# Row statistics taken in earlier blocks and the result stored in four parts

### What does this kernel compute?

```python
def norm(x):                                   # ahead of every mixer and feed-forward part
    return (x - mean(x, -1)) / sqrt(var(x, -1) + 1e-5)

# second graph network (layer 1): two rounds of edge attention, each with two batch norms, then
x_out = layernorm(x_rounds) * ln_g + ln_b      # statistics of each token's row

# last feed-forward part (layer 3), weights quantised
out = x + (silu(xn @ Wg.T) * (xn @ Wu.T)) @ Wd.T
```

### Which lines change?

Three things change. The turn of the adjacency matrix also takes `bn_stats` of the 16 input tiles, on VectorE behind the degrees, and the first norm only aggregates. In the second graph network ScalarE copies the turned tiles out of the banks in place of VectorE, VectorE takes `bn_stats` of each copied tile in the same block, and the `moments_stage` behind it only aggregates. The third down product of the last part stores its result four tiles at a time, each time its four additions are done, and the block that stored everything is gone.

```diff
             if trip_store:
+                made = k.lo if halves else k.valued
                 with sp.Fori(0, trips) as i:
-                    sp.wait_ge(k.lo.sem, i * width + k.lo.count(RING + width))
+                    sp.wait_ge(made.sem, i * width + made.count(RING + width))
                     for dst, src in trip_store(i):
                         sp.dma_start(dst, src).then_inc(k.aux2.sem, 16)
...
 def layer3_ffn(k):
...
+    def results(i):
+        return [(k.result.rearrange("(t p) d -> p t d", p=P)[:, bass.ts(i, RING), :], k.x[:, bass.ts(i, RING), :])]
...
-                          needs="chunk")
+                          needs="chunk", trip_store=results if part == 2 else None)
...
             dve.reciprocal(k.rdegree[:, :], k.rdegree[:, :]).then_inc(k.step.sem, 1)
+            for t in range(T):
+                dve.bn_stats(k.moments[:, t, :], k.x[:, t, :]).then_inc(k.stat.sem, 1)
...
-    moments_stage(k, t32, EPS, row_loads(k, "L1_gnn_ln_g", "L1_gnn_ln_b"))
+    moments_stage(k, t32, EPS, row_loads(k, "L1_gnn_ln_g", "L1_gnn_ln_b"), tiles=0)
...
+        @block.scalar
+        def _(act):
+            for t in range(T):
+                act.wait_ge(k.full.sem, k.full.count(t + 1))
+                act.activation(dst[:, t, :], k.bank[t % RING], ACT.Copy).then_inc(k.valued.sem, 1)
+
         @block.vector
         def _(dve):
             for t in range(T):
-                dve.wait_ge(k.full.sem, k.full.count(t + 1))
-                dve.tensor_copy(dst[:, t, :], k.bank[t % RING]).then_inc(k.valued.sem, 1)
+                dve.wait_ge(k.valued.sem, k.valued.count(RING + t + 1))
+                dve.bn_stats(k.moments[:, t, :], dst[:, t, :]).then_inc(k.stat.sem, 1)
...
-STATS_TAKEN = {"L0_gnn": 0, "L0_ffn": 0, "L1_ffn": 0, "L2_mix": 0, "L2_ffn": 1, "L3_gnn": 0}
+STATS_TAKEN = {"graph": 0, "L0_gnn": 0, "L0_ffn": 0, "L1_ffn": 0, "L2_mix": 0, "L2_ffn": 1, "L3_gnn": 0}
...
-        with nc.Block() as block:
-
-            @block.sync
-            def _(sp):
-                sp.dma_start(out.rearrange("(t p) d -> p t d", p=P), k.x[:, :, :]).then_inc(k.loaded.sem, 16)
-                sp.wait_ge(k.loaded.sem, k.loaded.count(16))
```

More of the change, by code:

```diff
@@ L1924, in layer3_ffn @@
     xn, gate, hidden = k.F(0), k.F32v(1), k.F(2)
+    def results(i):
+        return [(k.result.rearrange("(t p) d -> p t d", p=P)[:, bass.ts(i, RING), :], k.x[:, bass.ts(i, RING), :])]
     with joined(k):
-        for n in (4, 4, 3):
+        for part, n in enumerate((4, 4, 3)):
             wg = use_weight(k)
@@ L2698, in _ @@
             sp.wait_ge(k.loaded.sem, k.loaded.count(16))
-    done(k, full=T * NC, valued=T * NC, step=T + 2, loaded=16, aux=16 * T)
+    done(k, full=T * NC, valued=T * NC, step=T + 2, stat=T, loaded=16, aux=16 * T)
 def graph_stages(k):
@@ L3283, in _ @@
             for t in range(T):
-                dve.wait_ge(k.full.sem, k.full.count(t + 1))
-                dve.tensor_copy(dst[:, t, :], k.bank[t % RING]).then_inc(k.valued.sem, 1)
-    done(k, full=T, valued=T)
+                dve.wait_ge(k.valued.sem, k.valued.count(RING + t + 1))
+                dve.bn_stats(k.moments[:, t, :], dst[:, t, :]).then_inc(k.stat.sem, 1)
+    done(k, full=T, valued=T, stat=T)
 def weights_of(part):
@@ L3339, in build @@
         k = Core(ctx, nc, ins)
+        k.result = out
         quantized = lambda n: None if not n.startswith("L3_ffn") else "before" if n == "L3_ffn_gate0" else "by trips"
```

### What did one profiled run look like?

One profiled execution on the slowest core, in us unless ns is written; L12 is line 12 of the kernel. 1 busy time (PEld: TensorE's weight loads), 2 busy tenths in 40 slices (PEclk: granted clock), 3 DMA queues, 4 the chain that ended last, 5 costly groups with the idle time before them and its releaser, 6 DMA issues. The chain is left out here.

```text
span 6524.6 us, 111093 instructions
## 1 busy us (share of the span) xinstructions
PE 5311.9 (81%) x31740; PEld 2831.7 (43%) x32297; DVE 4029.2 (62%) x6494; ACT 1988.1 (30%) x3450; POOL 1852.6 (28%) x1466
## 2 busy tenths in 40 slices
PE   8979599988797879986787999376879876958898
PEld 3444244444342246652324665143434664423343
DVE  7864711344347978884697888755373666463665
ACT  0142111122220058852004886202222443220221
POOL 0013212000024347743434774201313420230110
PEclk9978699988999989998998999688889998979899
DMA  1030111111113135411413452103020001201101
GB/s 38 0 152 33 56 53 48 52 50 58 45 70 102 42 81 121 107 42 52 121 47 74 107 120 50 37 13 131 13 87 24 1 0 54 74 35 58 39 18 36
DMA packets 364161, 382.25 MB, mean 59 GB/s; under 512 B 197776, under 2 KB 262992, under 8 KB 363008
## 3 DMA queue, kind: packets, MB, share of 16 engines
q1 hardware_dynamic: 364032, 380.69, 19.9%
HBM read 292.35 MB, written 79.89 MB: 57 GB/s over the span
## 5 line engine op out<-in xcount | busy, mean ns | idle before, releaser
L313 PE MATMUL banks<-weights,store 128*128 128x512 bf16 (+3 forms) x6958 | 1405.1, 356 | 158.9 <-PEq L741 36.5
L313 PE MATMUL banks<-store 128*128 128x512 bf16 (+3 forms) x5260 | 1034.6, 344 | 235.1 <-DVE moments L2785 118.8
L313 PE MATMUL banks<-store,weights 128*128 (+1 forms) x4269 | 980.1, 388 | 146.0 <-PEq L3138 78.4
L313 PEld LDWEIGHTS banks<-weights,store 128*128 (+1 forms) x7080 | 687.7, 101 | 859.2 <-issue 233.2
L525 POOL TENSOR_TENSOR store<-tmp,store 128x512 f32 (+2 forms) x412 | 467.0, 1138 | 2028.4 <-ACT store L501 1613.2
L313 PEld LDWEIGHTS banks<-store 128*128 128x128 bf16 (+2 forms) x5344 | 440.4, 99 | 803.9 <-DVE moments L2785 239.2
L3036 ACT ACTIVATE banks<-banks 128x512 f32<-128x512 f32 x1024 | 594.4, 584 | 517.4 <-PE banks L2992 516.9
L313 PEld LDWEIGHTS banks<-store,weights 128*128 128x128 bf16 x4368 | 433.3, 100 | 692.9 <-issue 184.8
L2785 DVE CUSTOM_DVE_ANT_0 store<-banks,store 128x2048 bf16<-128x2048 f32 x256 | 574.9, 2289 | 51.4 <-POOL store L2804 18.1
L2930 POOL TENSOR_TENSOR store<-store 128x512 bf16<-128x512 f32 x384 | 439.9, 1159 | 254.2 <-ACT store L3047 254.1
L3017 PE MATMUL banks<-store 128*128 128x129 bf16 x3072 | 374.1, 222 | 54.1 <-POOL store L2930 53.9
(11 more groups left out here) (374 smaller groups left out, 7095.9 us busy)
## 6 DMA issues: line engine op xcount, KB each, us to landing
store<-k_dram SPq DMA_DIRECT2D x192, 256.0 KB
store<-at_dram SPq DMA_DIRECT2D x80, 512.0 KB, 4.9
store<-xn_dram SPq DMA_DIRECT2D x9, 4096.0 KB
xn_dram<-tmp SPq DMA_DIRECT2D x128, 256.0 KB, 2.0
store<-v_dram SPq DMA_DIRECT2D x64, 512.0 KB
store<-a_dram SPq DMA_DIRECT2D x48, 512.0 KB, 4.8
store<-q_dram SPq DMA_DIRECT2D x96, 128.0 KB, 2.9
store<-q_dram SPq DMA_DIRECT2D x192, 64.0 KB
```

Source lines behind the costliest of these rows:

```text
L313: last = pe.matmul(out, stationary, moving, start=start and n == 0, stop=stop and n == len(pairs) - 1, skip_group_check=True)
```

### What were the times without the change?

| | |
|---|---|
| median of 3 runs | 6525.64 us (6510.72 to 6526.22) |
| the profiled execution | 6526.43 us, span 6524.6 us |
| TensorE busy | 5311.9 us (81%) |
| VectorE busy | 4029.2 us (62%) |
| ScalarE busy | 1988.1 us (30%) |
| mean granted TensorE clock | 0.912 of full speed |

### What happened to the run time?

Run time stayed within half a per cent, down by 0.38%.

| | before | after |
|---|---|---|
| median of 6 runs | 6524.72 us (6510.72 to 6526.22) | 6495.97 us (6492.04 to 6500.47) |
| ratio, 95% interval | | 0.9962 [0.9949, 0.9975] |
| span of the profiled execution | 6524.6 us | 6494.6 us |
| mean granted TensorE clock, profiled execution | 0.912 | 0.915 |

The ratio times the time before is 24.8 us less (16 to 33 us); the medians lie 28.75 us apart and the two profiled spans 30.0 us.

What follows compares the result with a forecast made beforehand. Stages meet at barriers, so each place is bound by the engine or transfer its barrier waits for. Gains of 9.6 + 8.4 + 8.6 = 26.6 us off 6525.6 us gave 6499 us, range 6484 to 6516 us.

Steps and rivals of the forecast that it cites:

- the forecast's mechanism: In the three places touched, time is set by the engine or transfer the barrier waits for; gain 26.6 us.
- Entry: At the entry, sixteen row statistics behind the reciprocal end near 389.2 us, ahead of ScalarE; all 9.59 us leave the path.
- Turn in the second network: Second graph network: 9.6 us of statistics leave, less 0.7 us trailing and 0.5 us for row loads; gain 8.4 us.
- forecast 0.7: In the second network's turn, statistics trail ScalarE's copies by one tile, about 0.7 us.
- the allowance of 0.5 us for the two row loads: Second graph network: row loads run beside only the aggregation and the root; 0.5 us allowed for what may show.
- End: Final store: 12.85 us for 4096 KB shrinks to an estimated 4.2 us for the last 1024 KB; gain 8.6 us.
- a line through a transfer of 256 KB and the 4 MB store: Final store: 256 KB lands in 2.0 us, each further 256 KB takes 0.72 us, so the last 1024 KB 4.2 us.
- The way to a slower kernel: TensorE, with less rest, granted 0.905 for 0.912 over 5311.9 busy us: adds 41 us, about 6540 us; chance of slower 0.05.

### Why was the prediction right, and which term was off?

The main cause of the shorter time is that three pieces of serial time left the path: VectorE's row statistics behind two barriers, and most of the final store. By the trace they are 24.6 us: 9.47 us at the entry, 6.81 us in the second graph network and 8.29 us at the end. Each piece, put into the kernel alone, gave its length in the trace (9.49, 6.75 and 8.28 us) and a faster kernel (6514.1, 6515.1 and 6515.76 us, beside 6525.24 us). The forecast was 26.6 us less and 6499 us; measured were 6495.97 us and a ratio that stands for 24.8 us less, 16 to 33. The three places alone would give about 6501 us. That the median came out under the forecast, although the places gave 2.0 us less than forecast, is not the forecast's mechanism but luck; point 5 has what is known of it.

1. **Entry: 9.6 us forecast, 9.47 measured.** The sixteen statistics were to fit behind the degrees while ScalarE was still copying. They ended at 389.36 us against its 390.38 us, and the first norm then began with its 1.17 us aggregation. They had more room than that: the block also waited for the last store of the turned matrix, and the view of transfers from 385 to 394 us has its bytes moving until 392.6 us. The same work taken twice behind the barrier lengthened the entry by 9.78 us, so this place is worth what VectorE does in it.

2. **Turn in the second network: 8.4 us forecast, 6.81 measured. This is the term that was mis-sized.** Two parts of it held: 9.6 us of statistics left the second block, and the block of the turn grew by 0.58 us (11.81 to 12.39 us from first transpose to VectorE's last work; forecast 0.7). The miss is the allowance of 0.5 us for the two row loads, which the statistics had been hiding: they cost 2.1 us. Issued at 4160.33 us, they kept the block open 2.1 us beyond the aggregation's chain. Issued in the turn's block in place of it, with nothing else changed, they let the time from the turn's first transpose to the first normalise-and-add fall from 18.61 to 16.50 us. The view of transfers of the changed kernel shows them (forty slices of 0.125 us from 4160 us, busy share of the DMA engines in tenths, then GB/s):

```profile
DMA  0000000000616689696899987655320000000000
GB/s 0 0 0 0 0 0 0 0 0 0 98 16 213 213 213 213 98 197 148 262 328 311 344 328 295 230 229 197 147 82 33 0 0 0 0 0 0 0 0 0
...
rows<-in_rows SPq DMA_DIRECT2D x2, 256.0 KB
```

   The last bytes move in the slice that ends at 4163.9 us, 3.5 us after the first issue and 1.6 us after the chain was done. The forecast worked its 0.5 us out from no row; the one short transfer that it priced, a store of 256 KB that lands in 2.0 us, is not this one, as each load spreads one row over 128 partitions. The trace of the kernel before held the price (forty slices of 0.1 us from 4168 us):

```profile
DMA  0000000000003355483557877997995575221000
```

   There the two loads were issued at 4168.26 us and their bytes moved until 4171.7 us, 3.4 us, while the aggregation and the root that would be left to hide them took 1.9 us (4177.81 to 4179.70 us). The Trainium skill, in "DMA: Bandwidth & Descriptors" under "Rules for kernel authors", advises to issue a transfer early, compute, and wait on it late, so that its fixed setup cost overlaps. The run with the loads one block earlier agrees: the place was 2.1 us shorter.

3. **End: 8.6 us forecast, 8.29 measured.** The last 1 MB was put at 4.2 us, on a line through a transfer of 256 KB and the 4 MB store; the four stores landed in 4.2 to 4.3 us each, and 7.8 us for each group of four tiles left room for those ahead. The difference of 0.3 us is the tail: the last store was issued at 6490.0 us and the span ended at 6494.6 us, 4.6 us later. The Trainium skill, in "DMA: Bandwidth & Descriptors" under "Anatomy of one DMA", fits one transfer as about 2.0 us and its bytes at 436 GB/s, there for a transfer that GpSimd issues. An estimate from that page for 1 MB is 4.4 us; the 4.2 to 4.3 us of these stores, which SyncE issues, agree with it to 0.2 us.

4. **The way to a slower kernel did not happen.** With less rest TensorE might have been granted a lower clock, a mean of 0.905 for 0.912, at a price of 41 us. The 0.905 came from no row, and no run shows it: the mean granted clock was 0.912 before and 0.915 after in the profiled executions, and from 0.913 to 0.916 in all six executions of the changed kernel.

5. **What is left of the difference between the two profiles is not the three places.** Their spans lie 30.0 us apart, 5.4 us more than the places give. It comes from the last feed-forward part: 511.5 us at a mean granted clock of 0.93 in the one profile of before, 505.1 us at 0.96 after, over the same 1935 weight loads, less 1.0 us that the stretches ahead took longer. The unchanged kernel, profiled again, went from the second network to the last addition in 2322.6 us instead of 2329.2, so the same code shows such a difference. Seven of eight profiles have 2321.5 to 2325.9 us there, whether what stands ahead was shortened, left or lengthened by 9.8 us. Nor does arriving earlier quicken the last part: over its last 1919 weight loads the kernel before took 508.0 us, with the entry alone changed 507.2 us, with the turn alone changed 507.2 us and with the store alone changed 508.0 us, at 0.93 to 0.94. The fully changed kernel took 501.6 us, but so did the kernel before with the entry's statistics taken twice, 501.7 us, both at 0.96. What decides the clock in a given execution was not tried and stays open, and so does whether the changed kernel gains more than its 24.6 us on average: 16 to 33 us holds both answers.

TensorE's busy time seems to rise, 5311.9 to 5357.5 us. That is the record and not the chip: the page counts 31740 products before and 32296 after, with 32297 weight loads in both.

### What carries over to other kernels?

In a program of blocks that meet at barriers, look for an engine that waits for the barrier in one block and then works alone in the next. Its work moves into the wait at its full length as long as it ends before the last thing for which that block waits, an engine or a transfer; ask as well what the moved work was hiding, here two row loads, and read the price of those from their own rows, issue to last byte, before allowing for them. A change of half a per cent spread over several places is better read by cutting both traces at the same instructions than from whole runs, which scatter over 6 to 16 us here.

### What did the runs show of the hardware?

ScalarE emptied the banks faster than VectorE: twelve tiles of 128x512 float32 in 6.05 us, where VectorE's copies took 7.27 us. The statistics, twelve in 7.22 us, then set the pace, so the faster copy brought that block nothing. Four copies into bfloat16 at the entry had suggested no difference (2.43 us for four), but TensorE's sixteen products for them took 2.50 us there, at a granted clock of 0.50, and came at the same pace.

The large store moves at nearly one rate once it runs. In the kernel before, stretch by stretch (the column before the last digits is the DMA share, the last is GB/s):

```profile
6511.50:6513.50 2.00, 0.00 (x0) 0.00 (x0) 0.00 (x0) 0.00 (x0) 0.00 (x0) 1.00 0.39 148
6513.50:6516.00 2.50, 0.00 (x0) 0.00 (x0) 0.00 (x0) 0.00 (x0) 0.00 (x0) 0.97 1.03 383
6516.00:6520.00 4.00, 0.00 (x0) 0.00 (x0) 0.00 (x0) 0.00 (x0) 0.00 (x0) 0.50 1.04 388
```

A store of 4 MB ran at 383 to 388 GB/s here, the 1 MB store at the end of the changed kernel at 382 GB/s over 2 us. So splitting the result cost the last part no rate; it only let three quarters of it go out under the last product.
